# Forming x2 and x3 in two pieces of 512 columns, x3's first piece ahead of the adapter's scale

## The chip, the cores and the metric

The kernel runs on one core of one Trainium2 chip. The metric is the device time of one execution in microseconds (us). Five engines run side by side and wait for one another through semaphores: TensorE (PE in the profile, with its weight loads as PEld), VectorE (DVE), ScalarE (ACT), GpSimd (POOL) and SyncE (SP), which here only issues DMAs.

## The reference, cut to what matters

Four residual layers act on 64 sequences of 64 rows and 1024 columns. Each layer's weights are picked by a token of the sequence.

```
x = x + einsum('bct,bcd->bdt', x, W0[id0])                      # L0: 64 x 64 weights of an adapter
x = x + x @ W1.T + ((x @ A1[id1]) @ B1.T) * 0.5                 # L1: shared weights and a low-rank part
x = x + x @ W2[id0].T                                           # L2: 1024 x 1024 weights of an adapter (16 of them)
x = x + x @ W3.T + 2 * sum_e gate_e * ((x @ A3[e]) @ B3[e])     # L3: shared weights, 2 of 8 experts
```

## The kernel before

A tile is two sequences, 128 rows of 1024 columns, and there are 32 tiles (0 to 31). Products of L1 to L3 are done in fp16: an operand is scaled and split into a high and a low part, and three matmuls (high by high, high by low, low by high) give each block. A layer of a tile is 48 matmuls of 512 columns: the 24 of the first half (columns 0 to 511), then the 24 of the second. L1 and L3 gather in `psY`, L0 and L2 in `psZ`, each 1024 columns of PSUM.

The sequences are sorted by adapter on the chip, so an adapter's weights stay for several tiles. 15 times in the run the next tile needs a new one (the tiles before these are called adapter tiles here; they are tiles 2, 3, 6, 8, 11, 12, 14, 15, 16, 18, 21, 23, 26, 28 and 30, counted by the loop's variable `t`). Then, beside the matmuls of tile `t`, ScalarE loads 4 MB of weights into `raw` and bounds them in four chunks, VectorE works out their scale (`next_scale`, L758), ScalarE writes the high part of each chunk (L448) and VectorE the low part (L785): chunk 0 at once, chunks 1 to 3 after x3 (L992).

The order of the work is the order of the code on each engine. VectorE's, for tile `t` (`tile_step`, L978): x2 of `t` from `psY` (`add_x2`, L872); the gates of tile `t-1` and the split of x2; x1 of `t+1` and its split; `make_out(t-1)` (L891), which writes the output of tile `t-1` over x3 in place; `next_scale`; `add_x3(t)` (L885) from `psZ`; `make_low(t+1)`, the low-rank operand of the next tile's L1; the scale and split of x3; the low chunks 1 to 3.

TensorE's, for a pass of the loop: L1 of tile `t` with the low-rank operand's transpose (`low_transpose`, L1263) halfway through its first half; the projection of x3 of `t-1` (L1225); L0 of `t+1` (L1190); L3 of `t-1` into `psY`, which must wait until x2 of `t` has been read out of it (L1325); L2 of `t`. Between the two halves of L2 stands `next_row` (a transpose of the adapter's per-row maxima, L1347), and six matmuls into the second half `next_cast` (their maximum, sent back to all rows, L1351). VectorE turns the one into the other (L764) and takes the scale from it.

SyncE stores the output of tile `t-1` from x3's buffer in two DMAs (`store`, L349), after `make_out(t-1)`. `add_x3(t)` writes the same buffer, so it waits for `stored` (L884): both DMAs of tile `t-1` landed.

Of the kernel before, what the change touches and what calls it, by code (L numbers as in the profile page):

```python
# [5 lines left out]
ALU = mybir.AluOpType  # L6
# [14 lines left out]
PASSES = [(HI, HI), (HI, LO), (LO, HI)]  # L21
# [7 lines left out]
def cond_stack_kernel(nc, x, ids, W0, W1, A1, B1, W2, W3, A3, B3, shape_consts, out):  # L29
# [21 lines left out]
    BANK = 512  # L51
    HALVES = D // BANK
    assert 2 * C == P and NT * 2 == B and B >= 4 * NA

    with ExitStack() as ctx:
# [6 lines left out]
        def sem(name):  # L62
            return ctx.enter_context(nc.semaphore(name))
# [9 lines left out]
        b1 = sb("b1", [3 * R1, D], F16)  # L73
        b3 = sb("b3", [P, 2, D], F16)
# [3 lines left out]
        xin, x1, x2, x3 = (xs[:, i, :] for i in range(4))  # L78
# [12 lines left out]
        unscale = sb("unscale", [P, 4], F32)  # L91
# [22 lines left out]
        lowT = sb("lowT", [3 * R1, P], F16)  # L114
# [9 lines left out]
        hgT = sb("hgT", [P, 2, P], F16)  # L124
# [50 lines left out]
        psY = ps("psY", [P, D], F32)  # L175
        psZ = ps("psZ", [P, D], F32)
# [22 lines left out]
        stored = sem("stored")  # L199
# [22 lines left out]
        tile_wlo = sem("tile_wlo")  # L222

        l0_done, l1_done, l2_done, l3_done = (sem(f"l{n}_done") for n in range(4))
        a1of_ready = sem("a1of_ready")
        la1_done, la3_done = sem("la1_done"), sem("la3_done")
        lowT_done, hgT_done = sem("lowT_done"), sem("hgT_done")
        x_ready = [sem(f"x{n}_ready") for n in (1, 2, 3)]
# [12 lines left out]
        unscale_ready = [sem(f"unscale{n}_ready") for n in (1, 2, 3)]  # L241
# [5 lines left out]
        NCHUNK = WN // WCHUNK  # L247
# [7 lines left out]
        def at_adapter(prior):  # L255

            return prior + BY_TENSOR - 1
# [16 lines left out]
        def is_last(u):  # L274
            return isinstance(u, int) and u == NT - 1

        def x3_of(u):

            return xin if is_last(u) else x3
# [395 lines left out]
        def _(dve):  # L675
# [82 lines left out]
            def next_scale(t, n, prior, slot):  # L758

                with dve.If(n > 0):  # L760
                    weight_max(at_adapter(prior), 0)
                dve.drain().then_inc(tmax_ready, 1)
                dve.wait_ge(trow_done, t)
                nc.vector.tensor_reduce(wrow[:, 0:1], psU[0:1, ROW_AT:ROW_AT + P], X, ALU.max).then_inc(trowmax_ready, 1)  # L764
                with dve.If(n > 0):
                    dve.wait_ge(tcast_done, t)
                    dve.sem_inc(wall_ready, 1)
                    weight_scale_of(at_adapter(prior), psU[:, CAST_AT:CAST_AT + 1], slot + SLOT)
                    adapter_low(prior, slot, [0])
# [97 lines left out]
                split_rows(1, u)  # L867

            def add_x2(u):
                dve.wait_ge(l1_done, u + 1)  # L870
                dve.wait_ge(unscale_ready[0], u + 1)
                nc.vector.scalar_tensor_tensor(out=x2, in0=psY[:, :], scalar=unscale[:, 0:1], in1=x1,  # L872
                                               op0=ALU.mult, op1=ALU.add).then_inc(x_ready[1], 1)

            def make_x3(u, first):
                add_x3(u, first)
                split_rows(2, u)

            def add_x3(u, first):
                dve.wait_ge(l2_done, u + 1)  # L880
                dve.wait_ge(unscale_ready[1], u + 1)
                if not (first or is_last(u)):

                    dve.wait_ge(stored, u * 32)  # L884
                nc.vector.scalar_tensor_tensor(out=x3_of(u), in0=psZ[:, :], scalar=unscale[:, 1:2], in1=x2,  # L885
                                               op0=ALU.mult, op1=ALU.add).then_inc(x_ready[2], 1)

            def make_out(u):
                dve.wait_ge(l3_done, u + 1)
                dve.wait_ge(unscale_ready[2], u + 1)  # L890
                nc.vector.scalar_tensor_tensor(out=x3_of(u), in0=psY[:, :], scalar=unscale_of(2, u), in1=x3_of(u),  # L891
                                               op0=ALU.mult, op1=ALU.add).then_inc(out_ready, 1)
# [85 lines left out]
            def tile_step(t):  # L978
                x2_and_gates(t)
                add_x1(t + 1)  # L980
                n, prior, slot = new_adapter(dve, t + 1, 0)
                row_unscale(1, t)
                row_scale(0, t + 1)
                split_low(0, t + 1)
                make_out(t - 1)
                next_scale(t, n, prior, slot)
                add_x3(t, False)
                make_low(t + 1)
                row_scale(2, t)
                split_low(2, t)  # L990
                with dve.If(n > 0):
                    adapter_low(prior, slot, range(1, NCHUNK))  # L992
                second_adapter(t + 1)
# [4 lines left out]
            def link(ins):  # L998
# [20 lines left out]
                                           op0=ALU.mult, op1=ALU.add)  # L1019
# [7 lines left out]
                                           op0=ALU.mult, op1=ALU.subtract)  # L1027
            dve.wait_ge(counted, 1)
            link(nc.vector.scalar_tensor_tensor(out=scorerow[:, :], in0=psS[0:B, 0:B], scalar=float(NA), in1=idrowf[:, :],
                                                op0=ALU.mult, op1=ALU.subtract))  # L1030
# [6 lines left out]
                                                op0=ALU.mult, op1=ALU.add))  # L1037
# [21 lines left out]
            def ctl_row(n):  # L1059
# [13 lines left out]
                                           op0=ALU.mult, op1=ALU.add)  # L1073
# [91 lines left out]
            last = NT - 1  # L1165
# [11 lines left out]
        def _(pe):  # L1177
# [75 lines left out]
            def low_rank(n, terms, done):  # L1253

                for i, (lhsT, b) in enumerate(terms):
                    last = nc.tensor.matmul(psY[:, n * BANK:n * BANK + BANK], lhsT, b[:, n * BANK:n * BANK + BANK],  # L1256
                                            start=False, stop=(i == len(terms) - 1))
                if n == HALVES - 1:
                    last.then_inc(done, 1)

            def low_transpose(t):
                pe.wait_ge(low_ready, t + 1)
# [2 lines left out]

            def low_rank1(t, n):
                pe.wait_ge(lowT_copied, t + 1)
                low_rank(n, [(lowT[:, :], b1)], l1_done)

            def layer1(t, tiles_before):  # L1270
                pe.wait_ge(xT_ready[0], t * 16 + 16)
# [39 lines left out]

            def low_rank3(v, n):
                pe.wait_ge(hgT_copied, v + 1)
                low_rank(n, [(hgT[:, xp, :], b3[:, wp, :]) for xp, wp in PASSES], l3_done)

            def layer3(v, first):

# [36 lines left out]
            def layer2_half(t, variant, n, adapter_next):  # L1354

                for v in range(4):
                    with pe.If(variant == v):
                        for k in range(K):
                            if n == 1 and k == 2 and adapter_next:
                                next_cast(t)  # L1360
                            for i, (xp, wp) in enumerate(PASSES):
                                start, stop = k == 0 and i == 0, k == K - 1 and i == 2
                                cols = slice(n * BANK, n * BANK + BANK)
                                if v < 2:

                                    last = nc.tensor.matmul(psZ[:, cols], xT[1][:, xp, k, :], weights2(v, wp, k, n),  # L1366
                                                            start=start, stop=stop)
                                else:

                                    for h, slot in enumerate((v - 2, 3 - v)):  # L1370
                                        rows = slice(h * C, h * C + C)
                                        last = nc.tensor.matmul(psZ[rows, cols], xT[1][:, xp, k, rows],  # L1372
                                                                weights2(slot, wp, k, n), start=start, stop=stop)
                        if n == HALVES - 1:
                            last.then_inc(l2_done, 1)

            def layer2_first():

                pe.wait_ge(xT_ready[1], 16)

                pe.wait_ge(x_ready[0], 2)
                for c in range(NCHUNK):

                    pe.wait_ge(whi_ready, NCHUNK + c + 1)
                    pe.wait_ge(wlo_ready, NCHUNK + c + 1)
                    for n in range(HALVES):
                        for k in blocks_of(c):
                            for i, (xp, wp) in enumerate(PASSES):
                                last = nc.tensor.matmul(psZ[:, n * BANK:n * BANK + BANK], xT[1][:, xp, k, :],
                                                        weights2(0, wp, k, n),  # L1390
                                                        start=(k == 0 and i == 0), stop=(k == K - 1 and i == 2))
                last.then_inc(l2_done, 1)

            def variant_of(t):
                return pe.value_load(ctl[0:1, VARIANT, bass.ds(t, 1)], min_val=0, max_val=3)
# [19 lines left out]
            for n in range(4):  # L1415
                last = nc.tensor.matmul(psS[0:1, (n + 2) * B:(n + 3) * B], vals[:, n:n + 1], perm1h[:, :],
                                        start=True, stop=True)
            last.then_inc(sorted_done, 1)
            pe.wait_ge(ctl_ready, 1)
            for n, row in enumerate((srt[:, 2, :], srt[:, 3, :], parity[:, :])):  # L1420
                for h in range(2):
                    last = nc.tensor.matmul(psU[h * C:h * C + C, n * NT:n * NT + NT], ones[:, 0:C],
                                            row.rearrange("p (t h) -> p h t", h=2)[:, h, :], start=True, stop=True)
# [109 lines left out]
```

## Time and profile before

| | |
|---|---|
| median of 3 runs | 1312.36 us (1310.45 to 1312.58) |
| the profiled execution | 1313.66 us, its span 1311.9 us |
| TensorE busy | 1235.4 us, 94% of the span |
| VectorE busy | 684.8 us, 52% |
| ScalarE busy | 532.8 us, 41% |
| granted clock of TensorE | 0.979 on the mean |

The span is the time from the first to the last instruction. A row of a timeline gives the start and the length in us, the engine, the line, the operation with what it writes and reads, and in brackets how long the engine had been idle before it and whom it waited for. Rows of VectorE overlap by some 0.08 us: the next may start before the one before is recorded as ended.

### The profile page before, as it was taken

What the parts mean: (1) busy time and instruction counts of PE and PEld (TensorE: products, weight loads), DVE (VectorE), ACT (ScalarE), POOL (GpSimd) and SP (SyncE); (2) the same over time, 40 slices, a digit from 0 to 9 for tenths busy, and PEclk for the clock granted to TensorE, in tenths of its full rate; (3) what the DMA queues carried; (4) which work ended last, traced back from release to release, by engine and by line L of the source; (5) the groups of instructions that cost most, each with busy time, mean ns of one, the idle gap of its engine ahead of it and who ended that gap; (6) DMA issues with size and microseconds to landing.
All of it is one profiled execution on the core that took longest, in us unless ns stands there. A gap on an engine that the chain in (4) does not pass through costs nothing.

```text
span 1311.9 us, 22770 instructions
## 1 busy us (share of the span) xinstructions
PE 1235.4 (94%) x6771; PEld 595.8 (45%) x6772; DVE 684.8 (52%) x1682; ACT 532.8 (41%) x613; POOL 45.1 (3%) x71
## 2 busy tenths in 40 slices
PE   3779999999999999999998999999999999999987
PEld 1334444544444544444443444444444444444433
DVE  5864466335547435554664547345446436355452
ACT  5772464115244126524655144125253234262431
POOL 0100000000000000000000000000000000000000
PEclk8779999999999999999999999999999999999999
DMA  7603663436353355635644362354363363553611
GB/s 282 223 1 66 178 194 65 81 81 193 76 181 65 81 142 132 193 77 179 186 133 134 78 184 57 81 165 109 70 204 67 61 193 65 140 148 67 192 33 33
DMA packets 216071, 160.38 MB, mean 122 GB/s; under 512 B 198032, under 2 KB 198160, under 8 KB 206832
## 3 DMA queue, kind: packets, MB, share of 16 engines
q1 hardware_dynamic: 207408, 97.17, 33.2%
q10 hardware_dynamic: 8640, 62.92, 12.4%
q8 instruction: 13, 0.21, 0.1%
q14 instruction: 10, 0.08, 0.0%
HBM read 95.57 MB, written 16.78 MB: 86 GB/s over the span
## 4 chain that ended last, share of the span: by engine, by line
PE 70%; issue 6%; DVE 5%; ACT 4%; DVEq 3%; DMA 3%; ACTq 3%; SPq 0%
PE psY L1242 36%; PE psZ L1366 22%; PE psZ L1372 3%; PE psY L1256 3%; DMA x2T<-parts 3%; PE psZ L1190 2%; DVEq L802 2%; PE psS L1225 2%; DVE xs L885 1%; DVE w L785 1%; ACT parts L492 1%; ACT x3T L499 1%; ACTq L551 1%; DVE xs L872 1%; PE psS L1233 1%
## 5 line engine op out<-in xcount | busy, mean ns | idle before, releaser
L1242 PE MATMUL psY<-w,x1T 128*128 128x512 f16 x1584 | 363.9, 385 | 0.6 <-DVE w L785 0.6
L1242 PE MATMUL psY<-w,x3T 128*128 128x512 f16 x1488 | 331.6, 380 | 6.6 <-DVE xs L872 6.6
L1366 PE MATMUL psZ<-w,x2T 128*128 128x512 f16 x1296 | 293.2, 381 | 6.3 <-DMA x2T<-parts 6.3
L1242 PEld LDWEIGHTS psY<-w,x1T 128*128 128x128 f16 x1584 | 153.8, 99 | 179.4 <-issue 10.4
L1242 PEld LDWEIGHTS psY<-w,x3T 128*128 128x128 f16 x1488 | 143.5, 98 | 189.9 <-DVE xs L872 18.3
L1366 PEld LDWEIGHTS psZ<-w,x2T 128*128 128x128 f16 x1296 | 124.6, 98 | 153.1 <-issue 10.1
L857 DVE SCALAR_TENSOR_TENSOR parts<-xs,scale,parts 128x1024 f16<-128x1024 f32 x96 | 123.2, 1284 | 101.7 <-ACT parts L492 101.7
L785 DVE SCALAR_TENSOR_TENSOR w<-raw,wscale,w 128x2048 f32 (+1 forms) x64 | 148.0, 2350 | 39.1 <-ACT w L448 39.1
L448 ACT ACTIVATE w<-raw,wscale 128x2048 f32 (+1 forms) x64 | 124.7, 1995 | 89.8 <-DVE wscale L700 80.4
L492 ACT ACTIVATE parts<-xs,scale 128x1024 f16<-128x1024 f32 x96 | 110.2, 1148 | 61.1 <-DVE scale L824 52.9
L499 ACT ACTIVATE x3T<-xs 128x1024 bf16<-128x1024 f32 x30 | 31.7, 1057 | 240.1 <-DVE xs L885 240.1
L499 ACT ACTIVATE x2T<-xs 128x1024 bf16<-128x1024 f32 x31 | 32.8, 1056 | 223.0 <-DVE xs L872 217.5
L872 DVE SCALAR_TENSOR_TENSOR xs<-psY,unscale,xs 128x1024 f32<-128x1024 f32 x32 | 41.1, 1284 | 101.1 <-PE psY L1256 91.7
L885 DVE SCALAR_TENSOR_TENSOR xs<-psZ,unscale,xs 128x1024 f32<-128x1024 f32 x32 | 41.0, 1281 | 97.1 <-PE psZ L1366 80.4
L455 ACT ACTIVATE x1T<-raw 128x2048 bf16<-128x2048 f32 x45 | 85.7, 1905 | 5.1 <-issue 3.6
L428 POOL COPY a1of<-a 128x512 f16 x64 | 44.7, 699 | 1166.1 <-PE psS L1233 1140.4
L1190 PE MATMUL psZ<-xs,w 128*128 128x512 f32 x128 | 63.5, 620 | 1.1 <-DMA w<-in_W 1.1
L764 DVE TENSOR_REDUCE wrow<-psU 1x1 f32<-1x128 f32 x30 | 8.4, 278 | 102.2 <-PE psU L1347 102.2
L538 ACT COPY hgT<-psU 128x256 f16<-128x256 f16 x32 | 11.9, 372 | 96.3 <-PE psU L1309 96.0
L891 DVE SCALAR_TENSOR_TENSOR xs<-psY,unscale,xs 128x1024 f32<-128x1024 f32 x32 | 41.0, 1281 | 17.0 <-PE psY L1256 17.0
L1225 PEld LDWEIGHTS psS<-a,x3T 128*128 128x128 f16 x744 | 46.5, 98 | 7.4
L1225 PE MATMUL psS<-a,x3T 128*128 128x136 f16 x744 | 49.1, 222 | 0.0
(182 smaller groups left out, 842.7 us busy)
## 6 DMA issues: line engine op xcount, KB each, us to landing
raw<-in_W ACTq DMA_DIRECT2D x60, 1024.0 KB, 7.8
xs<-in_x SPq DMA_DIRECT2D x64, 256.0 KB, 3.4
out<-xs SPq DMA_DIRECT2D x64, 256.0 KB, 3.0
w<-in_W SPq DMA_DIRECT2D x8, 1024.0 KB, 9.3
raw<-in_W SPq DMA_DIRECT2D x4, 1024.0 KB, 11.5
w<-in_W SPq DMA_DIRECT2D x64, 16.0 KB, 2.1
w<-in_A SPq DMA_DIRECT2D x1, 640.0 KB, 3.9
w<-in_A SPq DMA_DIRECT2D x1, 544.0 KB, 11.5
```

What stands on the lines that cost most here:

```text
L448: nc.scalar.activation(dst(at, m), src[:, at:m], ACT.Copy, scale=scale_ap).then_inc(done, 1)
L455: nc.scalar.activation(over[:, 0:m - at], src[:, at:m], ACT.Abs, accum_out=partmax[:, column:column + 1]).then_inc(partmax_ready, adds)
L492: nc.scalar.activation(parts[:, HI, :], (x1, x2, x3_of(u))[n], ACT.Copy, scale=scale[:, n:n + 1]).then_inc(hi_ready[n], 1)
L499: nc.scalar.activation(over, (x1, x2, x3_of(u))[n], ACT.Abs, scale=2.0 ** -MEAN, accum_out=rowmax[:, n:n + 1]).then_inc(bound_ready[n], 1)
L785: nc.vector.scalar_tensor_tensor(out=lo(c, m), in0=src[:, c:m], scalar=scale_ap, in1=hi(c, m), op0=ALU.mult, op1=ALU.subtract).then_inc(lo ...
L857: nc.vector.scalar_tensor_tensor(out=parts[:, LO, :], in0=src, scalar=scale[:, n:n + 1], in1=parts[:, HI, :], op0=ALU.mult, op1=ALU.subtra ...
L872: nc.vector.scalar_tensor_tensor(out=x2, in0=psY[:, :], scalar=unscale[:, 0:1], in1=x1, op0=ALU.mult, op1=ALU.add).then_inc(x_ready[1], 1)
L885: nc.vector.scalar_tensor_tensor(out=x3_of(u), in0=psZ[:, :], scalar=unscale[:, 1:2], in1=x2, op0=ALU.mult, op1=ALU.add).then_inc(x_ready[ ...
L1190: last = nc.tensor.matmul(psZ[:, cols], w0[:, :], xin[:, cols], start=True, stop=True)
L1225: last = nc.tensor.matmul(psS[:, 0:n], xt[:, xp, k, :], w[:, wp, k * n:k * n + n], start=(k == 0 and i == 0), stop=(k == K - 1 and i == 2))
L1242: nc.tensor.matmul(psY[:, n * BANK:n * BANK + BANK], xt[:, xp, k, :], w[:, wp, k * D + n * BANK:k * D + n * BANK + BANK], start=(k == 0 an ...
L1366: last = nc.tensor.matmul(psZ[:, cols], xT[1][:, xp, k, :], weights2(v, wp, k, n), start=start, stop=stop)
```

## The change

x2 is formed in two instructions of 512 columns. The first waits for the end of L1's first half (`l1_half_done`), the second for the end of L1. x3 is formed in two pieces as well: the first waits for the end of L2's first half, for the scale of its rows, and for `stored`, and it stands inside `next_scale`, between the reduction of the row maxima and the adapter's scale; the second stands where x3 stood. TensorE counts up a semaphore at the end of each half of L1, L2 and L3; the output still waits for both halves of L3 and is formed in one instruction.

```diff
@@ next_scale
                 dve.wait_ge(trow_done, t)
                 nc.vector.tensor_reduce(wrow[:, 0:1], psU[0:1, ROW_AT:ROW_AT + P], X, ALU.max).then_inc(trowmax_ready, 1)
+                add_x3_half(t, False, 0)
                 with dve.If(n > 0):
                     dve.wait_ge(tcast_done, t)
@@ add_x2
-                dve.wait_ge(l1_done, u + 1)
                 dve.wait_ge(unscale_ready[0], u + 1)
-                nc.vector.scalar_tensor_tensor(out=x2, in0=psY[:, :], scalar=unscale[:, 0:1], in1=x1,
-                                               op0=ALU.mult, op1=ALU.add).then_inc(x_ready[1], 1)
+                for n, (done, ready) in enumerate(((l1_half_done, x2_half), (l1_done, x_ready[1]))):
+                    cols = slice(n * BANK, n * BANK + BANK)
+                    dve.wait_ge(done, u + 1)
+                    nc.vector.scalar_tensor_tensor(out=x2[:, cols], in0=psY[:, cols], scalar=unscale[:, 0:1],
+                                                   in1=x1[:, cols], op0=ALU.mult, op1=ALU.add).then_inc(ready, 1)
+                dve.wait_ge(x2_half, u + 1)
@@
+            def add_x3_half(u, first, n):
+                if n == 0:
+                    dve.wait_ge(unscale_ready[1], u + 1)
+                    if not (first or is_last(u)):
+
+                        dve.wait_ge(stored, u * 32)
+                done, ready = ((l2_half_done, x3_half), (l2_done, x_ready[2]))[n]
+                cols = slice(n * BANK, n * BANK + BANK)
+                dve.wait_ge(done, u + 1)
+                nc.vector.scalar_tensor_tensor(out=x3_of(u)[:, cols], in0=psZ[:, cols], scalar=unscale[:, 1:2],
+                                               in1=x2[:, cols], op0=ALU.mult, op1=ALU.add).then_inc(ready, 1)
+                if n == 1:
+                    dve.wait_ge(x3_half, u + 1)
@@ tile_step
                 next_scale(t, n, prior, slot)
-                add_x3(t, False)
+                add_x3_half(t, False, 1)
@@ layer2_half (and alike in low_rank and layer2_first)
-                        if n == HALVES - 1:
-                            last.then_inc(l2_done, 1)
+                        last.then_inc((l2_half_done, l2_done)[n], 1)
```

In VectorE's queue, in the loop of tile 2 to 30, this stood around the adapter's scale before (`wrow` the row's maximum, `wflip` the scale's first step, `w` the low part of chunk 0, `xs` x3):

```order
L764 TENSOR_REDUCE wrow<-psU 1x1 [waits trow_done]
L765 COMPARE_AND_BRANCH
L678 TENSOR_SCALAR wflip<-psU 128x1 [waits tcast_done]
...
L700 TENSOR_SCALAR wscale<-wflip 128x1
...
L785 SCALAR_TENSOR_TENSOR w<-raw,wscale,w 128x2048
L765 UNCONDITIONAL_BRANCH
L884 REGISTER_ALU [waits unscale2_ready,l2_done]
L885 SCALAR_TENSOR_TENSOR xs<-psZ,unscale,xs 128x1024 [waits stored]
L897 SCALAR_TENSOR_TENSOR lowm<-psS,c,lmask 128x128 [waits la1_done]
```

And this stands there now:

```order
L766 TENSOR_REDUCE wrow<-psU 1x1 [waits trow_done]
L890 REGISTER_ALU [waits unscale2_ready]
L894 SCALAR_TENSOR_TENSOR xs<-psZ,unscale,xs 128x512 [waits l2_half_done,stored]
L768 COMPARE_AND_BRANCH
L680 TENSOR_SCALAR wflip<-psU 128x1 [waits tcast_done]
...
L702 TENSOR_SCALAR wscale<-wflip 128x1
...
L788 SCALAR_TENSOR_TENSOR w<-raw,wscale,w 128x2048
L768 UNCONDITIONAL_BRANCH
L894 SCALAR_TENSOR_TENSOR xs<-psZ,unscale,xs 128x512 [waits l2_done]
L913 SCALAR_TENSOR_TENSOR lowm<-psS,c,lmask 128x128 [waits la1_done,x3_half]
```

The wait for `stored` has moved from behind the scale and chunk 0's low part to ahead of both.

Of x2, at the head of the loop's pass, VectorE's queue held one instruction; now it holds these, with the first of the gates' behind them:

```order
L877 SCALAR_TENSOR_TENSOR xs<-psY,unscale,xs 128x512 [waits l1_half_done,unscale1_ready]
L877 SCALAR_TENSOR_TENSOR xs<-psY,unscale,xs 128x512 [waits l1_done]
L936 ISA [waits x2_half]
L936 TENSOR_SCALAR lbias<-consts,tok 128x8
L938 ISA
```

The first piece no longer waits for the whole of L1.

## Rows read from the trace of the kernel before

**Rows 1.** TensorE's waits: for whom, us in total, times, longest.

```profile
PE psU L1263 <- DVE lowp L907: 14.4, 15, 4.1
PE psY L1242 <- DVE xs L872: 6.6, 15, 2.2
PE psZ L1366 <- DMA x2T<-parts: 6.3, 4, 3.4
```

**Rows 2.** Timeline of VectorE in adapter tile 6: start, us, what, idle before.

```profile
317.19 0.28 DVE L764 TENSOR_REDUCE wrow<-psU 1x1 f32<-1x128 f32 x1 [2.92 <-PE psU L1347]
318.91 0.16 DVE L678 TENSOR_SCALAR wflip<-psU 128x1 int32<-128x1 int32 x1 [1.44 <-PE psU L1351]
...
322.05 2.35 DVE L785 SCALAR_TENSOR_TENSOR w<-raw,wscale,w 128x2048 f32 x1 [2.39 <-ACT w L448]
324.32 1.28 DVE L885 SCALAR_TENSOR_TENSOR xs<-psZ,unscale,xs 128x1024 f32<-128x1024 f32 x1
325.51 0.34 DVE L897 SCALAR_TENSOR_TENSOR lowm<-psS,c,lmask 128x128 f32<-128x128 f32 x1
...
329.73 6.87 DVE L785 SCALAR_TENSOR_TENSOR w<-raw,wscale,w 128x2048 f32 x3
337.28 1.28 DVE L872 SCALAR_TENSOR_TENSOR xs<-psY,unscale,xs 128x1024 f32<-128x1024 f32 x1 [0.69 <-issue]
```

**Rows 3.** Timeline of TensorE, the same tile and the next: its two waits.

```profile
326.76 0.26 PE L1263 MATMUL psU<-identh,lowp 128*96 128x128 f16 x1 [0.74 <-DVE lowp L907]
...
338.62 6.65 PE L1242 MATMUL psY<-w,x3T 128*128 128x512 f16 x30 [0.21 <-DVE xs L872]
```

**Rows 4.** DMA issues of the page: times, KB each, us from issue to landing.

```profile
out<-xs SPq DMA_DIRECT2D x64, 256.0 KB, 3.0
```

**Rows 5.** Timeline of SyncE: second store's issue in tiles 2, 6, 7, 15, 30.

```profile
164.03 0.52 SPq L354 DMA_DIRECT2D out<-xs  x1
...
317.70 0.52 SPq L354 DMA_DIRECT2D out<-xs  x1
...
355.41 0.52 SPq L354 DMA_DIRECT2D out<-xs  x1
...
664.86 0.52 SPq L354 DMA_DIRECT2D out<-xs  x1
...
1241.19 0.52 SPq L354 DMA_DIRECT2D out<-xs  x1
```

**Rows 6.** Timeline of VectorE: the scale's first step in tiles 2, 15, 16, 30.

```profile
165.16 0.16 DVE L678 TENSOR_SCALAR wflip<-psU 128x1 int32<-128x1 int32 x1 [1.44 <-PE psU L1351]
...
665.01 0.16 DVE L678 TENSOR_SCALAR wflip<-psU 128x1 int32<-128x1 int32 x1 [1.43 <-PE psU L1351]
...
705.52 0.16 DVE L678 TENSOR_SCALAR wflip<-psU 128x1 int32<-128x1 int32 x1 [1.55 <-PE psU L1351]
...
1242.34 0.16 DVE L678 TENSOR_SCALAR wflip<-psU 128x1 int32<-128x1 int32 x1 [1.43 <-PE psU L1351]
```

**Rows 7.** Timeline of VectorE in tile 7, no adapter tile: x3, the next x2.

```profile
361.57 1.28 DVE L885 SCALAR_TENSOR_TENSOR xs<-psZ,unscale,xs 128x1024 f32<-128x1024 f32 x1 [5.41 <-PE psZ L1366]
...
373.02 1.28 DVE L872 SCALAR_TENSOR_TENSOR xs<-psY,unscale,xs 128x1024 f32<-128x1024 f32 x1 [5.78 <-PE psY L1256]
```

**Rows 8.** Timeline of ScalarE in tile 16: high parts of chunks 0 and 1.

```profile
709.64 3.90 ACT L448 ACTIVATE w<-raw,wscale 128x2048 f32 x2 [9.48 <-PE psZ L1372]
```

**Rows 9.** Stretches: us, busy us of PE, PEld, DVE, ACT, POOL, granted clock, DMA.

```profile
712.00:715.00 3.00, 0.75 (x4) 0.14 (x2) 3.00 (x2) 1.54 (x1) 0.34 (x1) 1.00 0.00 0
715.00:722.00 7.00, 5.17 (x13) 1.96 (x14) 5.69 (x13) 5.73 (x6) 0.00 (x0) 0.52 0.13 24
...
1262.00:1266.00 4.00, 4.00 (x20) 1.83 (x19) 3.65 (x17) 2.20 (x4) 0.00 (x0) 1.00 0.00 0
1271.00:1275.00 4.00, 4.00 (x12) 1.47 (x11) 0.00 (x0) 0.00 (x0) 0.00 (x0) 0.59 0.02 4
```

**Rows 10.** Timeline of TensorE: matmuls in and behind its longer waits.

```profile
107.11 8.34 PE L1242 MATMUL psY<-w,x3T 128*128 128x512 f16 x30 [2.19 <-DVE xs L872]
...
716.97 5.33 PE L1242 MATMUL psY<-w,x1T 128*128 128x512 f16 x12
...
1261.74 5.35 PE L1242 MATMUL psY<-w,x3T 128*128 128x512 f16 x24 [1.61 <-DVE xs L872]
...
1270.60 12.21 PE L1366 MATMUL psZ<-w,x2T 128*128 128x512 f16 x48 [3.39 <-DMA x2T<-parts]
```

More of the change, by code:

```diff
@@ L224, in cond_stack_kernel @@
         l0_done, l1_done, l2_done, l3_done = (sem(f"l{n}_done") for n in range(4))
+        l1_half_done, l2_half_done = sem("l1_half_done"), sem("l2_half_done")
+        x2_half, x3_half, out_half = sem("x2_half"), sem("x3_half"), sem("out_half")
         a1of_ready = sem("a1of_ready")
@@ L877, in make_x3 @@
                 split_rows(2, u)
-            def add_x3(u, first):
[L880 to L886, printed above, removed]
+            def add_x3_half(u, first, n):
[10 more added lines that the diff above has]
+                    dve.wait_ge(x3_half, u + 1)
+            def add_x3(u, first):
+                for n in range(HALVES):
+                    add_x3_half(u, first, n)
             def make_out(u):
+                dve.wait_ge(out_half, u + 1)
                 dve.wait_ge(l3_done, u + 1)
@@ L1257, in low_rank @@
                                             start=False, stop=(i == len(terms) - 1))
-                if n == HALVES - 1:
-                    last.then_inc(done, 1)
+                last.then_inc(done[n], 1)
             def low_transpose(t):
@@ L1267, in low_rank1 @@
                 pe.wait_ge(lowT_copied, t + 1)
-                low_rank(n, [(lowT[:, :], b1)], l1_done)
+                low_rank(n, [(lowT[:, :], b1)], (l1_half_done, l1_done))
             def layer1(t, tiles_before):
@@ L1313, in low_rank3 @@
                 pe.wait_ge(hgT_copied, v + 1)
-                low_rank(n, [(hgT[:, xp, :], b3[:, wp, :]) for xp, wp in PASSES], l3_done)
+                low_rank(n, [(hgT[:, xp, :], b3[:, wp, :]) for xp, wp in PASSES], (out_half, l3_done))
             def layer3(v, first):
@@ L1373, in layer2_half @@
                                                                 weights2(slot, wp, k, n), start=start, stop=stop)
-                        if n == HALVES - 1:
-                            last.then_inc(l2_done, 1)
+                        last.then_inc((l2_half_done, l2_done)[n], 1)
             def layer2_first():
@@ L1391, in layer2_first @@
                                                         start=(k == 0 and i == 0), stop=(k == K - 1 and i == 2))
-                last.then_inc(l2_done, 1)
+                        if c == NCHUNK - 1:
+                            last.then_inc((l2_half_done, l2_done)[n], 1)
             def variant_of(t):
```

## The prediction

> **What bounds the kernel now.** I read the busy times first: TensorE works 94% of the span, so only what it waits for can be won, and any new wait of it is lost. Its list of waits comes next. Apart from the start of the run, three entries matter: it waits 15 times for `lowp`, the low-rank operand of the next tile's L1, 14.4 us in all with one wait of 4.1; 15 times for x2, 6.6 us; and 4 times for the transposed x2 [rows 1]. The timelines say where. In tile 7, which takes in no adapter, VectorE sat idle 5.41 us before x3 and 5.78 before x2 [rows 7]: there it is early for everything, and TensorE loses nothing. The waits belong to the adapter tiles, and they have one shape: 0.74 us for `lowp`, then 0.21 us for x2 [rows 3]. They hang on one chain [rows 2]: TensorE's cast ends, VectorE takes the scale (318.91), ScalarE writes the high part of chunk 0, VectorE the low part (322.05), then x3 (324.32), then `lowp`, then the split of x3, the low chunks 1 to 3 (329.73) and x2 (337.28). From the scale to x2 VectorE or what feeds it is late throughout, and TensorE waits at the two places where it needs a result. So in an adapter tile whatever moves the scale moves TensorE, by the same amount.
>
> **The change part by part.** *Price of a piece.* 1024 columns take 1.28 us, and the next instruction starts 1.19 behind (324.32 to 325.51); 2048 columns from SBUF take 2.29 each when three follow one another (6.87 / 3) [rows 2]. 1024 columns more cost 1.10, so 512 fewer save 0.55: a piece lasts 0.73 and the next instruction starts 0.64 behind it. The bounds are 0.60 (half of 1.19) and 0.75.
>
> *x3's second piece* now stands between chunk 0's low part and `lowp`, so `lowp` follows 0.64 instead of 1.19 behind: 0.55 saved in each adapter tile. In the others VectorE waits for the end of L2 and then needs less; nobody waited there, so it is worth nothing.
>
> *x2's pieces.* In the other tiles x2 ends some 0.55 earlier, again where TensorE never waits. In an adapter tile VectorE comes to x2 when L1 has long ended, so both pieces run back to back: 0.64 + 0.73 = 1.37 against 1.28, 0.09 lost. L1's new semaphore counts cost TensorE no instruction.
>
> *x3's first piece* needs 0.64 us, and VectorE idles 1.44 us just there, between the row's maximum and the cast [rows 2]; that would hide it. But the piece also waits for `stored`, and everything on VectorE is queued behind it, the scale first. In tile 6 the second store of the previous tile's output is issued at 317.70 [rows 5], and a store lands 3.0 us after its issue [rows 4]: 320.70. The scale began at 318.91, so `stored` comes 1.79 us behind the point where the scale used to begin. Before, the same wait stood behind chunk 0 and was long over at 324.32. In tile 2 the distance is 164.03 + 3.0 - 165.16 = 1.87, in tile 15 664.86 + 3.0 - 665.01 = 2.85, in tile 30 1.85 [rows 5, 6]. The 14 adapter tiles other than 16 run from 1.8 to 2.85, 2.05 on the mean (from 28.7 summed over the same two rows of each). After the landing come the start of the piece (0 to 0.15; I take 0.1, nearer to the 0.15 between the cast's end and the scale's start) and the 0.64 of the piece. The scale is late by 2.05 + 0.1 + 0.64 = 2.79.
>
> The advice in the Trainium skill, "DMA: Bandwidth & Descriptors", section "Rules for kernel authors", speaks against the change: to overlap a DMA with compute, issue early and wait on its semaphore late. The row agrees, since the late wait cost nothing; were the wait over by then, the sum would be a gain of some 6 us, with it the sum is the loss below.
>
> *The sum of the chain.* `lowp` is late by 2.79 - 0.55 = 2.24, so TensorE's wait grows from 0.74 to about 2.98 (2.7 to 3.8 over the tiles). x2 ends 2.24 + 0.09 = 2.33 later. Over 14 tiles that is 32.6 us.
>
> *Tile 16* is another case. Its two halves use both adapter slots, so ScalarE may overwrite one only when L2 has ended: it began the high part at 709.64 after waiting for TensorE [rows 8], though the scale had begun at 705.52 [rows 6]. 2.8 us later the scale is still in time. There only the 0.55 counts, less 0.09: 0.5 won.
>
> *TensorE's clock.* A longer wait has a second price. In tile 16 TensorE waited 4.1 us, and the granted clock fell from 1.00 to 0.52 in the stretch behind (1.2 for 2.4 GHz) [rows 9]: 12 matmuls took 5.33 us [rows 10], where half of 24 in 5.35 is 2.68, so 2.65 were lost. Behind the wait of 2.19, 30 matmuls took 8.34 against 6.65 [rows 3, 10], 1.7 lost; behind 3.39, the stretch shows 0.59 and 48 took 12.21 against twice 5.35 [rows 9, 10], 1.5 lost. Behind 1.61 the clock stayed at 1.00 [rows 9, 10]. The new waits lie between 2.7 and 3.8, among those behind which it fell. I take 1.7 for a fall, and 12 falls in 14 tiles, as three cases do not make a rule. Of 1.7, 0.3 is covered by the wait for x2 that follows (0.21 + 0.09), leaving 1.4: 12 x 1.4 = 16.8. Where the next tile waits for the transposed x2 anyway (three waits, 6.3 - 3.39 = 2.9 in all [rows 1]), and behind tile 30 with its 1.61 [rows 10], this is absorbed: 2.9 + 1.4 = 4.3, or 3.7 for 12 of 14. That leaves 13.1.
>
> The Trainium skill, "TensorE: Matmul & The Clock Gate", section "HAM oscillation — how this bites in real kernels", tells of a kernel whose TensorE waits between groups of matmuls and starts each next group at half the clock. The rows behind the three longer waits agree; by that rule all 14 tiles pay, and the sum would be some 47 us, by the row of 1.61 alone none would, and it would be 32.
>
> *The ends.* Tiles 0 and 1 form x2 or x3 late and in two pieces, three times 0.09; the last tile's x3 is formed 0.55 earlier ahead of the final transposes, worth 0 to 0.55. I set these off against each other. In the other tiles the first piece waits for a landing at 355.41 + 3.0 = 358.4 [rows 5], over 3 us ahead of x3's old start at 361.57 [rows 7], so that wait is covered by VectorE's idle time.
>
> In all: 32.6 + 13.1 - 0.5 = 45 us on the profiled 1313.66 (span 1311.9): 1359. The median of the runs shown is 1312.36, 1.3 below the profiled time, so the forecast is 1357.
>
> **The rivals.** *The clock holds.* The chain is right, but waits of 2.7 to 3.8 us between busy stretches do not lower the clock, or seldom. For it: 1.61 did not. Against: 2.19 did. 32.6 - 0.5 = 32 us: 1344.
>
> *The clock falls each time, at tile 16's price.* 14 x (2.65 - 0.3) - 4.3 = 28.6 in place of 13.1: 1373. For it: tiles 3, 12 and 15 would wait 3.4 us or more, near tile 16's 4.1. Against: two of three falls cost less.
>
> *The first piece fits.* If `stored` were over at 318.2, by a store that lands sooner once VectorE waits for it or by a landing that the semaphore shows earlier, the piece would lie in the 1.44 us of idle time. The gain per adapter tile is 0.55 - 0.09 = 0.46, 15 x 0.46 = 7 us: 1305. Against it: the store is issued only at 317.70, its place behind `make_out` is unchanged, and 64 stores have a median of 3.0.
>
> *Nothing moves.* If the store landed about 0.5 us behind 318.2, the loss of the scale would eat the 0.46, and the time would stay at 1312. It takes a landing 2 us earlier than shown.
>
> **How the numbers follow.** Forecast (clock falls in most adapter tiles) 0.62; clock holds 0.22; falls at the full price 0.08; the piece fits 0.05; nothing moves 0.03. The range reaches from the rival with the clock held and a piece at its lower bound, 14 x 2.2 - 0.5 = 30 us or 1342, to 1373; I set 1341 to 1373. A measurement of this kernel tells about 0.2% from no change. The two last rivals give faster 0.05 and same 0.03, the rest slower.
>
> **What would show it.** Right: VectorE's idle time ahead of x3's first piece in the adapter tiles, ended by the DMA of the output, the scale's first step at once behind it; the wait for `lowp` at 2.7 to 3.8 us in 14 tiles and 3.5 in tile 16; the wait for x2 little changed; a granted clock near 0.5 in the stretches behind; other tiles as long as before. Wrong: the scale's first step still 1.4 us behind the row's maximum, or the wait for `lowp` below 0.74. If the waits are there and the clock is at 1.00 behind them, the first rival is it.

## The result, and the profile after

The changed kernel takes 1353.28 us (median; 1350.06 to 1353.46) against 1311.4 for the kernel before beside it: a ratio of 1.032, 95% interval 1.029 to 1.034. The forecast was 1357, its range 1341 to 1373. The profiled executions give 1353.46 (span 1351.7) and 1313.66 (span 1311.9), 39.8 us more.

The page's busy times and its chain that ended last (shares of the span, by engine and by line) show TensorE's work unchanged in number, 64 pieces more on VectorE (1746 instructions in place of 1682), and new idling:

```profile
PE 1249.0 (92%) x6771; PEld 600.6 (44%) x6772; DVE 703.2 (52%) x1746; ACT 534.5 (40%) x613; POOL 63.8 (5%) x71
...
PE 62%; ACT 7%; issue 6%; DVE 6%; DMA 5%; SPq 4%; DVEq 2%; ACTq 1%
PE psY L1258 38%; PE psZ L1381 10%; PE psZ L1387 3%; DMA out<-xs 3%; PE psZ L1206 3%; PE psS L1241 3%; PE psY L1272 2%; ACT w L450 2%; DMA x2T<-parts 2%; ACT parts L494 2%; SPq L333 2%; SPq L355 2%; DVE parts L860 2%; ACT x1T L457 2%; DVEq L805 1%
```

TensorE executes the same 6771 instructions, but is busy 1249.0 us instead of 1235.4. On the chain, which is followed back from the last instruction, the store of the output (`DMA out<-xs`, and SyncE's L355 that issues it) has taken a place: SyncE's share (`SPq`) was 0% before and is 4% now.

The waits, of TensorE and then of VectorE (us in total, times, longest), answer to [rows 1]:

```profile
PE psU L1278 <- DVE lowp L923: 45.4, 15, 3.6
PE psY L1258 <- DVE xs L877: 5.4, 6, 2.3
PE psZ L1381 <- DMA x2T<-parts: 4.0, 2, 3.4
...
DVE xs L894 <- DMA out<-xs: 78.2, 30, 4.1
```

The wait for `lowp` has grown from 14.4 to 45.4 us; those for x2 and for the transposed x2 have shrunk, because behind a lowered clock TensorE comes there later, as the rows below show. The last line is new: VectorE waits for the store of the output in each of the tiles 1 to 30.

VectorE's timeline in adapter tile 6, with the second store's issue on SyncE among its rows, answers to [rows 2, 5]:

```profile
324.01 0.28 DVE L766 TENSOR_REDUCE wrow<-psU 1x1 f32<-1x128 f32 x1 [2.92 <-PE psU L1362]
...
324.58 0.52 SPq L356 DMA_DIRECT2D out<-xs  x1
...
327.57 0.75 DVE L894 SCALAR_TENSOR_TENSOR xs<-psZ,unscale,xs 128x512 f32<-128x512 f32 x1 [3.29 <-DMA out<-xs]
328.24 0.15 DVE L680 TENSOR_SCALAR wflip<-psU 128x1 int32<-128x1 int32 x1
...
331.37 2.43 DVE L788 SCALAR_TENSOR_TENSOR w<-raw,wscale,w 128x2048 f32 x1 [2.39 <-ACT w L450]
333.72 0.74 DVE L894 SCALAR_TENSOR_TENSOR xs<-psZ,unscale,xs 128x512 f32<-128x512 f32 x1
334.38 0.34 DVE L913 SCALAR_TENSOR_TENSOR lowm<-psS,c,lmask 128x128 f32<-128x128 f32 x1
...
346.15 1.41 DVE L877 SCALAR_TENSOR_TENSOR xs<-psY,unscale,xs 128x512 f32<-128x512 f32 x2 [0.69 <-issue]
```

The row's maximum is known at 324.3, and then VectorE does nothing for 3.29 us, until the store issued at 324.58 has landed. The scale's first step stands 4.23 us behind the start of the row's maximum (324.01 to 328.24); before it stood 1.72 behind (317.19 to 318.91). TensorE, in the same tile and in tile 8, answers to [rows 3, 10], and two stretches there to [rows 9] (the value behind the five busy times is the granted clock):

```profile
335.62 0.31 PE L1278 MATMUL psU<-identh,lowp 128*96 128x128 f16 x1 [2.79 <-DVE lowp L923]
335.72 4.43 PE L1258 MATMUL psY<-w,x1T 128*128 128x512 f16 x12
...
415.05 0.26 PE L1278 MATMUL psU<-identh,lowp 128*96 128x128 f16 x1 [2.79 <-DVE lowp L923]
415.14 2.75 PE L1258 MATMUL psY<-w,x1T 128*128 128x512 f16 x12
...
427.05 3.19 PE L1258 MATMUL psY<-w,x3T 128*128 128x512 f16 x14 [0.34 <-DVE xs L877]
```

```profile
335.00:341.00 6.00, 5.38 (x18) 2.20 (x19) 4.72 (x12) 5.44 (x6) 0.00 (x0) 0.72 0.19 36
415.00:421.00 6.00, 5.95 (x29) 2.77 (x30) 4.80 (x8) 5.16 (x5) 0.00 (x0) 1.00 0.30 57
```

Both waits are 2.79 us. Behind the first the granted clock has fallen from 2.4 to 1.2 GHz for part of the stretch and 12 matmuls take 4.43 us; behind the second it has not, and they take 2.75. Where it fell, TensorE no longer waits for x2; where it did not, it waits 0.34.

### The profile page after: what moved, and what is told of

Its sections match the earlier page's. It is cut to its first block, busy times and chain, and to the rows that moved or that the text cites. A ratio compares the mean times of both kernels' runs of the same rounds, so it can differ in the third digit from the quotient of the medians.

```text
span 1351.7 us, 22867 instructions
## 1 busy us (share of the span) xinstructions
PE 1249.0 (92%) x6771; PEld 600.6 (44%) x6772; DVE 703.2 (52%) x1746; ACT 534.5 (40%) x613; POOL 63.8 (5%) x71
## 4 chain that ended last, share of the span: by engine, by line
PE 62%; ACT 7%; issue 6%; DVE 6%; DMA 5%; SPq 4%; DVEq 2%; ACTq 1%
PE psY L1258 38%; PE psZ L1381 10%; PE psZ L1387 3%; DMA out<-xs 3%; PE psZ L1206 3%; PE psS L1241 3%; PE psY L1272 2%; ACT w L450 2%; DMA x2T<-parts 2%; ACT parts L494 2%; SPq L333 2%; SPq L355 2%; DVE parts L860 2%; ACT x1T L457 2%; DVEq L805 1%
## 5 line engine op out<-in xcount | busy, mean ns | idle before, releaser
L1258 PE MATMUL psY<-w,x1T 128*128 128x512 f16 x1584 | 378.5, 396 | 0.6 <-DVE w L788 0.6
L1258 PEld LDWEIGHTS psY<-w,x1T 128*128 128x128 f16 x1584 | 157.7, 102 | 189.9 <-issue 29.2
L430 POOL COPY a1of<-a 128x512 f16 x64 | 63.4, 991 | 1184.3 <-PE psS L1249 1158.1
L894 DVE SCALAR_TENSOR_TENSOR xs<-psZ,unscale,xs 128x512 f32<-128x512 f32 x64 | 47.8, 748 | 137.2 <-DMA out<-xs 78.2
L877 DVE SCALAR_TENSOR_TENSOR xs<-psY,unscale,xs 128x512 f32<-128x512 f32 x64 | 46.7, 749 | 90.3 <-PE psY L1272 80.1
L907 DVE SCALAR_TENSOR_TENSOR xs<-psY,unscale,xs 128x1024 f32<-128x1024 f32 x32 | 41.0, 1281 | 21.2 <-PE psY L1272 21.2
L1278 PE MATMUL psU<-identh,lowp 128*96 128x128 f16 x32 | 8.0, 251 | 45.4 <-DVE lowp L923 45.4
```

The source lines that it names most:

```text
L430: nc.gpsimd.tensor_copy(a1of[:, :, h::2, :].rearrange("p k a r -> p a k r"), a1_by_label[:, :, :, bass.ds(at, R1)]).then_inc(a1of_ready, 1)
L894: nc.vector.scalar_tensor_tensor(out=x3_of(u)[:, cols], in0=psZ[:, cols], scalar=unscale[:, 1:2], in1=x2[:, cols], op0=ALU.mult, op1=ALU.a ...
L1258: nc.tensor.matmul(psY[:, n * BANK:n * BANK + BANK], xt[:, xp, k, :], w[:, wp, k * D + n * BANK:k * D + n * BANK + BANK], start=(k == 0 an ...
```

## The experiments

The theory under test: the loss is the wait for the output's store, which the first piece brings ahead of the adapter's scale, and, as a second part, the clock that falls behind TensorE's longer waits. Against it stand that the pieces themselves cost (more instructions, more waits), and that the slower matmuls are hidden and cost nothing.

| run | median us | ratio to before (95%) |
|---|---|---|
| the change | 1353.28 | 1.032 (1.029 to 1.034) |
| x2 in pieces alone | 1313.45 | 1.002 (1.001 to 1.003) |
| the wait alone moved | 1350.54 | 1.029 (1.027 to 1.032) |
| output in a buffer of its own | 1304.6 | 0.995 (0.993 to 0.996) |
| first piece behind the scale | 1303.53 | 0.994 (0.992 to 0.997) |
| TensorE kept at work in the wait | 1340.52 | 1.022 (1.020 to 1.024) |
| output buffer, x2 whole | 1302.4 | 0.994 (0.992 to 0.995) |
| first piece behind the scale, x2 whole | 1304.48 | 0.995 (0.993 to 0.997) |

The kernel before took 1311.31 beside the first four experiments and 1310.98 beside the last three.

### x2 in pieces alone

x3 stays whole and stands where it stood; only the change's `add_x2` is kept.

```diff
@@ next_scale
-                add_x3_half(t, False, 0)
@@ tile_step
                 next_scale(t, n, prior, slot)
-                add_x3_half(t, False, 1)
+                add_x3(t, False)
```

> x2 in two pieces as in the change, x3 whole and behind the scale as before. Theory (the wait for the output's store, ahead of the scale, makes the loss): TensorE's wait for lowp stays at some 14.4 us in all, the scale starts 1.4 us behind the row's maximum; x2's two pieces cost 0.09 us in each of 15 adapter tiles, 1.3 us, so 1312.7 against 1311.4, a ratio of 1.001. Rival A (two pieces are what costs, by their own time and their waits): a good part of the 42 us stands here, 1325 or more. Rival B (x2's earlier end is worth something): below 1310.

Measured: 1313.45 us, 2.1 more than before. TensorE's waits, and VectorE's x2 in an adapter tile:

```profile
PE psU L1268 <- DVE lowp L913: 14.4, 15, 4.1
PE psY L1248 <- DVE xs L876: 8.4, 15, 2.3
```

```profile
333.16 1.41 DVE L876 SCALAR_TENSOR_TENSOR xs<-psY,unscale,xs 128x512 f32<-128x512 f32 x2 [0.69 <-issue]
```

The wait for `lowp` is that of before to the tenth. The two pieces take 1.41 us against 1.28, so TensorE's waits for x2 rise by 8.4 - 6.6 = 1.8 us. x2's pieces are a small loss: some 2 of the change's 42 us stand here, and rival A falls. That x2 ends sooner in the other tiles is worth nothing: rival B falls.

### The wait alone moved

Before, with one wait in another place, carried there by the write of one unused number.

```diff
                 nc.vector.tensor_reduce(wrow[:, 0:1], psU[0:1, ROW_AT:ROW_AT + P], X, ALU.max).then_inc(trowmax_ready, 1)
+                dve.wait_ge(stored, t * 32)
+                nc.vector.memset(wrow[:, 1:2], 0.0)
                 with dve.If(n > 0):
@@ add_x3
-                if not (first or is_last(u)):
-
-                    dve.wait_ge(stored, u * 32)
```

> Before, with only the wait for the output's store moved: it stands behind the row's maximum and ahead of the scale, carried by a write of one unused number; x2 and x3 whole, x3 where it was. Theory: the scale starts behind the store's landing, some 2.2 us later than before in 14 adapter tiles; nothing is saved between chunk 0 and lowp, so TensorE waits some 0.74 + 2.2 = 2.9 us for lowp there, as in the change, and the clock falls behind most of these waits: 14 x 2.2 = 31 us and 5 to 13 of the clock, 1348 to 1356. Rival A (the first piece's own time ahead of the scale makes the loss): no more than 1315.

Measured: 1350.54 us, 39 of the 42 us, with x2 and x3 whole. Its waits, of TensorE and of VectorE, and VectorE in tile 6:

```profile
PE psU L1262 <- DVE lowp L906: 49.4, 15, 4.1
...
DVE wrow L766 <- DMA out<-xs: 79.8, 30, 4.3
```

```profile
329.06 0.06 DVE L766 MEMSET wrow<- 1x1 f32 x1 [3.33 <-DMA out<-xs]
329.25 0.16 DVE L678 TENSOR_SCALAR wflip<-psU 128x1 int32<-128x1 int32 x1
...
332.40 2.35 DVE L787 SCALAR_TENSOR_TENSOR w<-raw,wscale,w 128x2048 f32 x1 [2.39 <-ACT w L448]
334.67 1.28 DVE L884 SCALAR_TENSOR_TENSOR xs<-psZ,unscale,xs 128x1024 f32<-128x1024 f32 x1
```

The instruction that carries the wait lasts 0.06 us, so it is the wait that delays the scale. Rival A, by which the piece's own time makes the loss, falls. TensorE's wait for `lowp` came out 4 us above the expected 14.4 + 31; the last section returns to it.

### The output in a buffer of its own

The change, but x3's first piece waits for no store any more, only for L2 and the scale of its rows. The output's own instruction now waits for the store of the tile before.

```diff
+        outb = sb("outb", [P, D], F32)
@@ store
-                    sp.dma_start(out[bass.ds(b, 1)].rearrange("b c d -> (b c) d"), x3_of(u)[h * C:h * C + C, :]
+                    sp.dma_start(out[bass.ds(b, 1)].rearrange("b c d -> (b c) d"), outb[h * C:h * C + C, :]
@@ add_x3_half
-                    if not (first or is_last(u)):
-
-                        dve.wait_ge(stored, u * 32)
@@ make_out
+                if not (isinstance(u, int) and u == 0):
+                    dve.wait_ge(stored, u * 32)
-                nc.vector.scalar_tensor_tensor(out=x3_of(u), in0=psY[:, :], scalar=unscale_of(2, u), in1=x3_of(u),
+                nc.vector.scalar_tensor_tensor(out=outb[:, :], in0=psY[:, :], scalar=unscale_of(2, u), in1=x3_of(u),
```

> The change as it is, but the output is written to a buffer of its own and stored from there, so x3's first piece waits for no store (the output's instruction waits for the store one tile before, long over). Theory: the piece runs in the 1.44 us that VectorE idles behind the row's maximum, the scale starts where it did before, lowp comes 0.55 us sooner, x2 0.09 later from its start: 0.46 won in 15 adapter tiles, 7 us, 1304.5, a ratio of 0.995; waits for lowp of 0.2 us. Rival A (piece and order cost, not the store): 1330 or more. Rival B (the pieces' gain is eaten elsewhere): within 2 us of 1311.

Measured: 1304.6 us, the ratio 0.995 that was expected. TensorE's waits, and VectorE in tile 6:

```profile
PE psY L1258 <- DVE xs L878: 8.5, 15, 2.3
...
PE psU L1278 <- DVE lowp L923: 6.4, 15, 3.5
```

```profile
317.00 0.28 DVE L767 TENSOR_REDUCE wrow<-psU 1x1 f32<-1x128 f32 x1 [2.92 <-PE psU L1362]
317.21 0.73 DVE L892 SCALAR_TENSOR_TENSOR xs<-psZ,unscale,xs 128x512 f32<-128x512 f32 x1
318.72 0.16 DVE L681 TENSOR_SCALAR wflip<-psU 128x1 int32<-128x1 int32 x1 [0.78 <-PE psU L1366]
```

The same piece in the same place delays nothing without the store: it follows the row's maximum at once, VectorE still idles 0.78 us behind it, and the scale is 1.72 behind the row's maximum, as before the change. What the change was able to bring is here, and the wait for the store turned it into a loss.

### The first piece behind the scale

No new buffer; the piece and its wait change places with the scale.

```diff
                 nc.vector.tensor_reduce(wrow[:, 0:1], psU[0:1, ROW_AT:ROW_AT + P], X, ALU.max).then_inc(trowmax_ready, 1)
-                add_x3_half(t, False, 0)
                 with dve.If(n > 0):
                     dve.wait_ge(tcast_done, t)
                     dve.sem_inc(wall_ready, 1)
                     weight_scale_of(at_adapter(prior), psU[:, CAST_AT:CAST_AT + 1], slot + SLOT)
+                add_x3_half(t, False, 0)
+                with dve.If(n > 0):
                     adapter_low(prior, slot, [0])
```

> The change, with x3's first piece, its wait for the store with it, moved behind the adapter's scale and ahead of chunk 0's low part, where VectorE idles 2.39 us until ScalarE has written the high part. Theory: the store has landed by then in 11 of 14 adapter tiles (in tiles 3, 12 and 15 it delays the low part by up to 0.35), so the scale is on time, lowp comes 0.55 sooner and x2 ends 0.46 sooner: 14 x 0.46 less 0.8, 5.6 us won, 1306, a ratio of 0.996. Rival A (any place ahead of chunk 0's low part costs, by the wait for the store): 1330 or more. Rival B (one more branch costs what the piece saves): within 2 us of 1311.

Measured: 1303.53 us, 0.994. VectorE in tile 6:

```profile
314.21 0.16 DVE L680 TENSOR_SCALAR wflip<-psU 128x1 int32<-128x1 int32 x1 [1.44 <-PE psU L1367]
...
316.06 0.75 DVE L895 SCALAR_TENSOR_TENSOR xs<-psZ,unscale,xs 128x512 f32<-128x512 f32 x1 [1.11 <-DMA out<-xs]
317.43 2.35 DVE L789 SCALAR_TENSOR_TENSOR w<-raw,wscale,w 128x2048 f32 x1 [0.62 <-ACT w L450]
```

VectorE still waits for the store, 1.11 us, but in a place where it would wait for ScalarE's high part anyway; 0.62 us are left behind the piece. So waiting for the store is not a cost in itself. It costs where the scale is queued behind it.

### TensorE kept at work in the wait

The change, with 36 small transposes into a PSUM bank that nothing reads in the loop, ahead of `lowp`'s transpose; `new` is read per tile, so that they run only where the tile before was an adapter tile.

```diff
@@ layer1
+            FILL = 36
...
                 product(xT[0], w1, 0, FIRST)
+                with pe.If(new > 0):
+                    for _ in range(FILL):
+                        nc.tensor.transpose(psT[:, HI, 0, :], identh[:, :], identh[:, :])
```

> The change, with 36 transposes of 128 columns into a PSUM bank that nothing reads in the loop, on TensorE ahead of lowp's transpose, in the tiles behind an adapter tile alone: some 2 us of work where TensorE otherwise waits 2.8 to 3.6 us for lowp, so 0.8 to 1.6 us of idling are left. lowp comes no sooner. Theory (a second part of the loss is the clock that falls behind these waits): no fall behind them, so the 12 matmuls ahead of the first half's end take 2.75 us everywhere; x2's waits of 0.34 and some of the waits for the transposed x2 come back; 1343 to 1346 against the change's 1353, 2.4 to 2.7% over the kernel before. Rival A (the slower matmuls are hidden anyway, the store's wait makes all of the loss): 1352 to 1354, as the change. Rival B (the filling work delays lowp's transpose): over 1355.

Measured: 1340.52 us, 12.8 under the change, 29.5 over the kernel before. TensorE in tile 6, and the granted clock from 110 to 1250 us (behind the five busy times; 0.98 in the same stretch of the change):

```profile
330.86 2.17 PE L1309 MATMUL psT<-identh 128*128 128x128 f16 x36
333.81 0.26 PE L1282 MATMUL psU<-identh,lowp 128*96 128x128 f16 x1 [0.78 <-DVE lowp L923]
333.91 2.75 PE L1258 MATMUL psY<-w,x1T 128*128 128x512 f16 x12
```

```profile
110.00:1250.00 1140.00, 1116.04 (x6543) 554.58 (x6542) 590.81 (x1461) 435.25 (x514) 52.87 (x58) 1.00 0.47 120
```

VectorE's scale in tile 6 is 4.23 us behind the row's maximum (322.19 to 326.42), as in the change, so `lowp` comes no sooner, yet the kernel is faster: with 2.17 us of the wait filled, the clock stays at 2.4 GHz and the 12 matmuls behind take 2.75 us in all 15 adapter tiles. Rival A here, by which slow matmuls are hidden anyway, falls, and so does rival B, by which the fill delays `lowp`'s transpose.

That tells the two parts apart, with one correction. In tile 16 the kernel before pays for a fall too, and the fill prevented that one as well: 12 matmuls take 2.75 us instead of 5.33 [rows 10], and TensorE then waits 0.34 for x2, so some 2.2 us are won that the change had not lost. The expected sum had left this out, and the run came out 2.5 us under its range. Without tile 16, of the change's 42 us some 32 are the wait's (29.5 + 2.2). The clock's part is 12.8 - 2.2 = 10.6 by the medians and 7.6 by the profiled executions, which are 9.8 apart: some 8 to 11 us.

### x2 whole, with either cure

The two cures again, with x2 whole as before.

```diff
-                for n, (done, ready) in enumerate(((l1_half_done, x2_half), (l1_done, x_ready[1]))):
-                    cols = slice(n * BANK, n * BANK + BANK)
...
+                nc.vector.scalar_tensor_tensor(out=x2, in0=psY[:, :], scalar=unscale[:, 0:1], in1=x1,
+                                               op0=ALU.mult, op1=ALU.add).then_inc(x_ready[1], 1)
```

> As the one with the output in a buffer of its own, but x2 is whole as before: only x3 is in two pieces, the first ahead of the scale with no store to wait for. Theory: waits for lowp of 0.2 us as there, for x2 of 0.21 to 0.26 in place of 0.34: 0.09 to 0.13 less in each of 15 adapter tiles, 1.3 to 2 us under it, 1303 against 1311.3, a ratio of 0.993 to 0.994. Rival (x2's earlier end in the other tiles is worth something): equal to it or slower.

> x3 in two pieces with the first behind the adapter's scale and ahead of chunk 0's low part, no new buffer, x2 whole as before. Theory: waits for lowp of 0.28 us, for x2 of 0.25; 1.3 to 2 us under the one with x2 in pieces too, 1302 against 1311.3, a ratio of 0.993. Rival (x2's earlier end is worth something): equal to it or slower.

Measured: 1302.4 and 1304.48 us. The waits for x2 are as expected in both, 6.7 us in place of 8.5 and 8.9. The first time is 2.2 us below its counterpart, as expected; the second is 1.0 above, where 1.3 to 2 below were expected. The intervals of all four overlap, so these runs cannot tell on the whole time what the traces show in the waits. The lowest median is that of x3 in two pieces with the output in its own buffer and x2 whole, 1302.4 us, a ratio of 0.994 to the kernel before.

## Why the prediction was right, and which step missed

- *The price of a piece*: 0.73 us and 0.64 to the next instruction were worked out; 0.75 and 0.67 are measured (327.57 to 328.24). x3's second piece saves 0.53 instead of 0.55; x2's pair costs 0.13 (1.41 against 1.28) instead of 0.09. Both estimates were a little low.
- *The wait for the store*: the piece starts 2.99 us behind the second store's issue (324.58 to 327.57), 3.1 had been put down for it. The scale is then 4.23 us behind the row's maximum instead of 1.72, 2.51 late in tile 6; by the prediction's terms it is 1.79 + 0.1 + 0.64 = 2.53. The sum over 14 tiles behind the mean of 2.05 comes to 28.9, not 28.7, which would raise the forecast by 0.2 us.
- *The chain*: 31.4 us more waiting for `lowp` (14 times 2.24) were forecast less 0.55 in tile 16; 31.0 came (45.4 - 14.4), in waits of 2.78 to 3.57 us. The loss that is left with TensorE kept at work, some 32 us, is the 32.6 - 0.5 of the sum. Moving the wait alone costs nearly the same, and taking the store away turns the loss into a gain of 7 us, the figure of the rival in which the piece fits.
- *Tile 16*: its wait went from 4.08 to 3.55, as the 0.55 said.
- *The clock* is the step that was mis-sized: 13.1 us were put down and some 8 to 11 were lost. I took 12 falls in 14 tiles; the profiled execution has 9, besides that of tile 16. The page's group of L1's matmuls is busy 14.6 us longer than the 363.9 of before, 1.6 for a fall against the 1.7 assumed; the count was at fault, not the price:

```profile
L1258 PE MATMUL psY<-w,x1T 128*128 128x512 f16 x1584 | 378.5, 396 | 0.6 <-DVE w L788 0.6
```

  The absorption came out right by luck. The waits for the transposed x2, 7.7 us before (6.3 and 1.4 in tile 16), are 4.0 now, 3.7 less, and 3.7 were set down. But that figure counted 1.4 behind tile 30, where no fall came and both waits stayed (1.73 and 3.40), and it left out the wait of 1.4 in tile 16, which the fall behind tile 15 took up. Three falls fewer at 1.4 are 4 us, most of the 5.5 by which 1359 lay over the profiled 1353.46.
- *The other tiles* are as long as before: from one row's maximum to the next, tiles that load no adapter take 37.4 or 37.6 us in both kernels, each within 0.01. In tile 7 the first piece starts at 367.99 and the second only at 371.65, behind the end of L2: the wait for the store lies in idle time.

The Trainium skill, "TensorE: Matmul & The Clock Gate", section "HAM oscillation — how this bites in real kernels", tells of a kernel that pays at each group of matmuls, behind waits of some 3 to 5 us. The trace agrees for the waits of 3.55 and 3.57 us, tile 16's among them: all four were followed by a fall. Of the 11 waits of 2.78 to 2.92 us, six were; so in this execution the sum in which all 14 tiles pay is too high.

## What to carry to other kernels

Before an instruction is moved up in an engine's queue, list every wait that it brings along and what is queued behind it: here a piece of 0.75 us fitted into 1.44 us of idle time, and its wait for a store, harmless in the old place, made the scale 2.5 us late. Such a wait can be kept if it stands where the engine waits for something later anyway, or removed with one more buffer. When a new wait is put on TensorE, price the matmuls behind it as well as the wait: some 8 to 11 of the 42 us were lost in work that the change did not touch.

## What the runs showed of the hardware

Two waits of the same length can end differently. Behind 2.79 us in tile 6 the granted clock fell, behind 2.79 in tile 8 it did not, with the same matmuls on both sides. In tile 16 of the version with the piece behind the scale, even 3.55 us left the clock alone, while the same 3.55 us in tile 16 of the change cost 2.6 us; the first of these, then the second:

```profile
709.61 0.26 PE L1279 MATMUL psU<-identh,lowp 128*96 128x128 f16 x1 [3.55 <-DVE lowp L924]
709.70 2.75 PE L1259 MATMUL psY<-w,x1T 128*128 128x512 f16 x12
```

```profile
739.66 0.34 PE L1278 MATMUL psU<-identh,lowp 128*96 128x128 f16 x1 [3.55 <-DVE lowp L923]
739.79 5.33 PE L1258 MATMUL psY<-w,x1T 128*128 128x512 f16 x12
```

Over the nine traces of this case, 13 of the 14 waits for `lowp` of 3.5 to 4.1 us were followed by slow matmuls (4.0 us and more for 12, in place of 2.75), 10 of the 22 waits of 2.8 to 3.3 us, and none of the 99 under 1.7 us. A fall is therefore an outcome with odds; what decides it was not tried. One execution of each kernel is traced, so the counts of falls, the 9 among them, can differ in another execution; whether they make the spread between executions is not shown.

A later instruction can also meet a new neighbour. GpSimd's two copies of the next tile's A1 columns begin when TensorE has read the old ones. Before, they met x3; now, and with the wait alone moved, they meet the low part of chunk 0. GpSimd's timelines, of before, of the change, and of the wait alone in tile 21, with VectorE's low part there:

```profile
324.23 1.37 POOL L428 COPY a1of<-a 128x512 f16 x2 [36.01 <-PE psS L1233]
```

```profile
331.04 3.23 POOL L430 COPY a1of<-a 128x512 f16 x2 [36.01 <-PE psS L1249]
```

```profile
933.79 3.23 POOL L428 COPY a1of<-a 128x512 f16 x2 [36.00 <-PE psS L1232]
...
933.90 2.65 DVE L787 SCALAR_TENSOR_TENSOR w<-raw,wscale,w 128x2048 f32 x1 [2.39 <-ACT w L448]
```

The copies take 3.23 us instead of 1.37, and the low part 2.43 (tile 6 of the change) and 2.65 (tile 21 of the wait alone) instead of 2.35. The Trainium skill, "SBUF — State Buffer", section "Who interferes with whom", calls the port pair that the two engines share an exclusive lock, and says that a VectorE instruction with two SBUF inputs contends with a GpSimd instruction that reads SBUF. The trace agrees: the low part reads `raw` and its high part from SBUF, and the two take turns. A low part that starts 0.11 us behind the copies is 0.30 longer, 0.33 behind 0.08, and 0.54 behind (tile 21 of the change, 932.37 and 932.91) not at all; one that starts ahead of them (tile 6 of the wait alone, 332.40 and 332.48) keeps its 2.35, and the copies alone wait. x3 reads `psZ` from PSUM and only x2 from SBUF, and beside it the copies took 1.37.

With the wait alone moved, the low part is 0.3 to 0.44 us longer in seven of the 14 tiles other than 16, 2.5 us together. That is part of the 4 us by which this version exceeded its expected wait for `lowp`; the rest stays open.
